# DMA and weight splits in order of need, masks on GpSimd, rows of x on ScalarE, and the eighth batch transposed ahead of the output product

## The diff under test

The five weights of the first attention are loaded and split one by one, and x is loaded by SyncE behind the context. GpSimd makes the masks, in place of VectorE. Three of the four value products stand ahead of the first transposes. ScalarE scales the first half of the rows of x for the first feed-forward part, in place of VectorE. The eighth batch of the attention is turned back ahead of the output product, and two steps of the ternary weights come later on VectorE. The output product is cut into pairs of batches, with other work between them. The numbers of filling matmuls change from 3 and 5 to 4 and 6. Declarations of semaphores are left out below.

```diff
-                3: [(2, k) for k in range(4)], 4: [(2, 4), (2, 5)], 6: [(3, k) for k in range(4)], 7: [(3, 4), (3, 5)]}
+                3: [(2, k) for k in range(4)], 4: [(2, 4), (2, 5)], 6: [(3, k) for k in range(4)]}
...
-ACT_NORMS = [(0, 0), (0, 1), (3, 0), (4, 0), (5, 0)]
+ACT_NORMS = [(0, 0), (0, 1), (2, 0), (3, 0), (4, 0), (5, 0)]
...
@@ -267,11 +267,19 @@
 
         @block.sync
         def _(sp):
-            sp.dma_start(w0[:, 0:W_Q, :, :], t["w0"][:, 0:W_Q]).then_inc(in_wkv, 16)
+            def load_w0(w):
+                sp.dma_start(w0[:, w, :, :], t["w0"][:, w]).then_inc(in_w[w], 16)
+
             for c in range(NC):
+                load_w0(W_K + c)
                 sp.dma_start(ct[:, :, cols(c)], t["ctx"][:, :, cols(c)]).then_inc(in_ctx[c], 16)
+            for c in range(NC):
+                s = slice(c * BPC, (c + 1) * BPC)
+                sp.dma_start(x[:, s, :], t["x"][:, s, :]).then_inc(in_x[c], 16)
+            load_w0(W_Q)
             sp.dma_start(cst[:, :], t["cst"]).then_inc(in_cst, 16)
-            sp.dma_start(w0[:, W_Q:, :, :], t["w0"][:, W_Q:]).then_inc(in_w0, 16)
+            load_w0(W_G)
+            load_w0(W_O)
             sp.dma_start(w1[:, :], t["w1"]).then_inc(in_w1, 16)
             for i in range(NG):
                 if i >= 1:
@@ -330,11 +338,22 @@
                     pool.wait_ge(nm_done, ACT_NORMS.index((i, c)) + 1)
                     pool.tensor_tensor(nb[:, s], nm[:, s], rs[:, s], ALU.mult).then_inc(rstd_ready[i], 1)
 
+            pool.wait_ge(in_mask, 32)
+            pool.wait_ge(ctx_lo, 1)
+            link(pool.tensor_copy(maskc[:, :], maskc8[:, :].bitcast(U8)))
+            link(pool.tensor_scalar(maskb[:, :], maskc[:, :], 1.0, BIG, ALU.subtract, ALU.mult))
+            for b in range(B):
+                ones = vp[:, b, 0:NH * (HD + 1)].rearrange("p (h d) -> p h d", d=HD + 1)[:, :, HD:HD + 1]
+                pool.tensor_copy(ones, maskc[:, b:b + 1, None].broadcast_to([P, NH, 1])).then_inc(masks_ready, 1)
             rstd(0)
 
-            pool.wait_ge(w0_hi, 1)
-            pool.tensor_tensor(w0l[:, :, :, :], w0[:, W_Q:, :, :], w0h[:, :, :, :].bitcast(F32),
-                               ALU.subtract).then_inc(w0_lo, 1)
+            def weights_low(w):
+                i = w - W_Q
+                pool.wait_ge(w0_hi, i + 1)
+                pool.tensor_tensor(w0l[:, i, :, :], w0[:, w, :, :], w0h[:, i, :, :].bitcast(F32),
+                                   ALU.subtract).then_inc(w0_lo, 1)
+
+            weights_low(W_Q)
             pool.wait_ge(in_cst, 16)
             pool.tensor_copy(sel[:, :, :], cst[:, C_SEL:C_SEL + B][:, :, None].broadcast_to([P, B, P])
                              ).then_inc(sel_ready, 1)
@@ -358,6 +377,9 @@
             for b in range(B):
                 masked_keys(b)
                 if b == 1:
+                    weights_low(W_G)
+                    weights_low(W_O)
+                    pool.wait_ge(w0_lo, 3)
                     masked_low_queries(0)
                     masked_low_queries(1)
             pool.wait_ge(w1_hi, 1)
@@ -423,26 +445,26 @@
             act.dma_start(maskr8[:, :], t["maskr"]).then_inc(in_mask, 16)
             act.wait_ge(pool_set, 1)
             preload(ACT.Copy)
-            act.wait_ge(in_wkv, 16)
             for c in range(NC):
-                s = slice(c * BPC, (c + 1) * BPC)
-                act.dma_start(x[:, s, :], t["x"][:, s, :]).then_inc(in_x[c], 16)
-
-            split_hi(wkvh[:, :, :, :], w0[:, 0:W_Q, :, :]).then_inc(wkv_hi, 1)
-            for c in range(NC):
+                act.wait_ge(in_w[W_K + c], 16)
+                split_hi(wkvh[:, W_K + c, :, :], w0[:, W_K + c, :, :]).then_inc(wkv_hi, 1)
                 act.wait_ge(in_ctx[c], 16)
                 split_hi(cth[:, :, cols(c)], ct[:, :, cols(c)]).then_inc(ctx_hi, 1)
             act.dma_start(gamma[:, :], t["gamma"]).then_inc(in_small, 16)
             act.dma_start(beta[:, :], t["beta"]).then_inc(in_small, 16)
-            act.wait_ge(in_w0, 16)
-            split_hi(w0h[:, :, :, :], w0[:, W_Q:, :, :]).then_inc(w0_hi, 1)
-            act.wait_ge(in_w1, 16)
-            split_hi(w1h[:, :], w1[:, 0:W1_SPLIT]).then_inc(w1_hi, 1)
-
-            for j in range(KT * NC):
-                c, hd = divmod(j, KT)
-                act.wait_ge(k_full, j + 1)
-                split_hi(kh[:, hd, cols(c)], bank[j]).then_inc(k_hi, 1)
+
+            def keys_high(c):
+                for hd in range(KT):
+                    act.wait_ge(k_full, c * KT + hd + 1)
+                    split_hi(kh[:, hd, cols(c)], bank[c * KT + hd]).then_inc(k_hi, 1)
+
+            def weights_high(w):
+                act.wait_ge(in_w[w], 16)
+                split_hi(w0h[:, w - W_Q, :, :], w0[:, w, :, :]).then_inc(w0_hi, 1)
+
+            keys_high(0)
+            keys_high(1)
+            weights_high(W_Q)
 
             def x_rows(b):
                 return x[:, b, :]
@@ -464,14 +486,20 @@
                     else:
                         split_hi(xth[:, e, cols(c)], bank[j]).then_inc(xt_hi[i], 1)
 
+            norm_rows(0, 0, x_rows)
+            norm_rows(0, 1, x_rows)
             act.wait_ge(in_small, 48)
-            for c in range(NC):
-                norm_rows(0, c, x_rows)
-            xt_high(0)
+            xt_high(0, [0])
+            xt_high(0, [1])
+            weights_high(W_G)
             for j in range(KT * NC):
                 c, hd = divmod(j, KT)
                 act.wait_ge(q_full, j + 1)
                 split_hi(qh[:, hd, cols(c)], bank[4 + j]).then_inc(q_hi, 1)
+                if j == 0:
+                    weights_high(W_O)
+            act.wait_ge(in_w1, 16)
+            split_hi(w1h[:, :], w1[:, 0:W1_SPLIT]).then_inc(w1_hi, 1)
 
             def gate_rows(r):
                 act.wait_ge(g_full, r + 1)
@@ -560,7 +588,7 @@
             xt_high(1, [1])
             scope1_over(act)
 
-            for j in range(H1 * NC):
+            def copy_keys1(j):
                 h, c = divmod(j, NC)
                 act.wait_ge(k1_full, j + 1)
                 act.activation(k1t[:, h, cols(c)], bank[j], ACT.Copy).then_inc(k1_done, 1)
@@ -578,8 +606,13 @@
                 act.wait_ge(f["acc_done"], k + 1)
                 act.activation(sq[:, u % 2, :], mid[:, 1 - u % 2, :], ACT.Square).then_inc(f["sq_done"], 1)
 
+            copy_keys1(0)
             slot0_copy(tern[:, 0, :], 0)
+            copy_keys1(1)
+            norm_rows(2, 0, x_rows)
             xt_high(2, [0])
+            copy_keys1(2)
+            copy_keys1(3)
             preload(ACT.Silu)
             xt_high(2, [1])
             act.wait_ge(f["acc_done"], 2)
@@ -662,24 +695,20 @@
                 dve.wait_ge(dve_chain, n[0])
 
 
-            dve.wait_ge(wkv_hi, 1)
-            dve.tensor_tensor(wkvl[:, :, :, :], w0[:, 0:W_Q, :, :], wkvh[:, :, :, :].bitcast(F32),
-                              ALU.subtract).then_inc(wkv_lo, 1)
             for c in range(NC):
+                dve.wait_ge(wkv_hi, c + 1)
+                dve.tensor_tensor(wkvl[:, W_K + c, :, :], w0[:, W_K + c, :, :], wkvh[:, W_K + c, :, :].bitcast(F32),
+                                  ALU.subtract).then_inc(wkv_lo, 1)
                 dve.wait_ge(ctx_hi, c + 1)
                 dve.tensor_tensor(ctl[:, :, cols(c)], ct[:, :, cols(c)], cth[:, :, cols(c)].bitcast(F32),
                                   ALU.subtract).then_inc(ctx_lo, 1)
 
-            dve.wait_ge(in_mask, 32)
-            dve.wait_ge(pool_set, 1)
-            link(dve.tensor_copy(maskc[:, :], maskc8[:, :].bitcast(U8)))
-            link(dve.tensor_scalar(maskb[:, :], maskc[:, :], 1.0, BIG, ALU.subtract, ALU.mult))
-            link(dve.tensor_scalar(maskr[:, :], maskr8[:, :].bitcast(U8), 1.0, BIG / STRIP, ALU.subtract, ALU.mult))
-            for b in range(B):
-                ones = vp[:, b, 0:NH * (HD + 1)].rearrange("p (h d) -> p h d", d=HD + 1)[:, :, HD:HD + 1]
-                dve.tensor_copy(ones, maskc[:, b:b + 1, None].broadcast_to([P, NH, 1])).then_inc(masks_ready, 1)
-            dve.wait_ge(in_cst, 16)
-            dve.tensor_copy(groupb[:, :], cst[:, C_GROUP:C_GROUP + P]).then_inc(masks_ready, 1)
+            def masks():
+                dve.wait_ge(in_mask, 32)
+                dve.tensor_scalar(maskr[:, :], maskr8[:, :].bitcast(U8), 1.0, BIG / STRIP, ALU.subtract,
+                                  ALU.mult).then_inc(rows_masked, 1)
+                dve.wait_ge(in_cst, 16)
+                dve.tensor_copy(groupb[:, :], cst[:, C_GROUP:C_GROUP + P]).then_inc(rows_masked, 1)
 
             def norm_stats(i, c, rows, eps, slope=1.0):
                 s = slice(c * BPC, (c + 1) * BPC)
@@ -736,9 +765,9 @@
             for c in range(NC):
                 dve.wait_ge(in_x[c], 16)
                 norm_stats(0, c, x_rows, EPS_RMS * EPS_LN, 1.0 + EPS_RMS)
-            for c in range(NC):
                 for hd in range(KT):
                     keys_low(c * KT + hd)
+            dve.wait_ge(masks_ready, B)
```

(73 more changed lines are left out.)

## The computation

```python
x = x + L0_xattn(layernorm(x), ctx, mask, norm_w, wq, wk, wv, wo, wg)
x = x + L0_ffn(layernorm(x), w_gate_up, w_proj)
x = x + L1_xattn(layernorm(x), ctx, ctx, Wh, wg_w, wo_w, gamma, beta)
x = x + L1_ffn(layernorm(x), packed weights and scales)

def L0_xattn(hidden, memory, mask, norm_w, wq, wk, wv, wo, wg):
    x = rmsnorm(hidden, norm_w)
    q, k, v = heads16(x @ wq.T), heads16(memory @ wk.T), heads16(memory @ wv.T)
    attn = softmax(where(mask, q @ k.T * 0.25, -inf))    # fully masked rows give 0
    return sigmoid(x @ wg.T) * (merge(attn @ v) @ wo.T)

def L0_ffn(x, w_gate_up, w_proj):    # ternary weights, groups of 64
    gate, up = split(x @ ternary(w_gate_up).T)
    return rms_norm(silu(gate) * up) @ ternary(w_proj).T
```

## The kernel as it stood

| | us |
|---|---|
| time, median of 3 runs | 359.34 (357.93 to 359.8) |
| profiled execution: time, span | 356.83, 355.0 |
| TensorE matmul busy | 319.2 (90%) |
| VectorE busy | 263.0 (74%) |
| ScalarE busy | 157.7 (44%) |
| GpSimd busy | 92.7 (26%) |
| mean granted TensorE clock | 0.986 |

### Profiler output for the unedited kernel

How to read it: one execution, slowest core, us unless ns; L and a number is a source line. 1 busy time by engine, 2 the same in 40 slices (tenths; PEclk the granted TensorE clock), 3 DMA queues, 4 the chain that set the end, 5 groups by cost and what they waited for, 6 DMA issues and landing times.

```text
span 355.0 us, 5950 instructions
## 1 busy us (share of the span) xinstructions
PE 319.2 (90%) x2234; PEld 265.8 (75%) x2234; DVE 263.0 (74%) x475; ACT 157.7 (44%) x236; POOL 92.7 (26%) x74
## 2 busy tenths in 40 slices
PE   7959887867597999999897998999999999999995
PEld 5748765545474788888785977888888888888884
DVE  1596999793959778789877978795867777776754
ACT  4653578999515454543744552231313131313130
POOL 1074452212003244444404020303122130404040
PEclk9969999999999999999999899999999999999999
DMA  7900022020005100000020000311112020200003
GB/s 227 379 3 1 0 91 90 2 89 4 0 2 141 39 1 0 0 0 3 0 87 4 0 3 0 89 29 62 51 40 69 20 86 3 88 1 0 0 0 120
DMA packets 7100, 16.15 MB, mean 45 GB/s; under 512 B 1064, under 2 KB 3240, under 8 KB 7080
## 3 DMA queue, kind: packets, MB, share of 16 engines
q1 hardware_dynamic: 5304, 14.69, 13.0%
q10 hardware_dynamic: 1776, 1.18, 1.2%
HBM read 14.82 MB, written 1.05 MB: 45 GB/s over the span
## 4 chain that ended last, share of the span: by engine, by line
PE 50%; issue 31%; DVE 9%; ACT 5%; POOL 4%; POOLq 0%; DVEq 0%; ACTq 0%
PE ps L1247 8%; PE ps L1243 8%; PE ps L1244 8%; PE ps L1259 4%; PE ps L1260 4%; PE ps L1262 4%; DVE mx L761 2%; PE ps L1001 2%; ACT xn L454 2%; PE ps L1013 2%; POOL rs L325 2%; PE ps L993 1%; PE ps L995 1%; PE ps L994 1%; PE ps L1358 1%
## 5 line engine op out<-in xcount | busy, mean ns | idle before, releaser
L874 DVE TENSOR_TENSOR mid<-ps,gact 128x512 f32<-128x512 f32 x48 | 33.1, 690 | 40.4 <-PE ps L1247 33.4
L650 ACT ACTIVATE gact<-ps 128x512 f32<-128x512 f32 x32 | 19.1, 597 | 90.8 <-PE ps L1247 90.8
L401 POOL TENSOR_TENSOR sll<-wf,slh 128x1536 fp32r<-128x1536 f32 x8 | 28.6, 3571 | 106.2 <-ACT slh L412 106.2
L1243 PE MATMUL ps<-xth,slh 128*128 128x512 f32 x128 | 50.7, 396 | 0.0
L1247 PE MATMUL ps<-xth,sll 128*128 128x512 f32 x128 | 50.7, 396 | 0.0
L1244 PE MATMUL ps<-xtl,slh 128*128 128x512 f32 x128 | 50.4, 394 | 0.0
L1259 PE MATMUL ps<-slh,hidh 128*128 128x256 f32 x128 | 36.2, 282 | 1.4 <-DVE hidl L880 1.3
L1262 PE MATMUL ps<-sll,hidh 128*128 128x256 f32 x128 | 36.2, 283 | 0.0
L1260 PE MATMUL ps<-slh,hidl 128*128 128x256 f32 x128 | 36.2, 282 | 0.0
L880 DVE TENSOR_TENSOR hidl<-mid,hidh 128x512 fp32r<-128x512 f32 x48 | 33.2, 693 | 1.7
L878 DVE CAST hidh<-mid 128x512 fp32r<-128x512 f32 x48 | 31.9, 664 | 1.6
(11 more groups left out here) (189 smaller groups left out, 749.5 us busy)
## 6 DMA issues: line engine op xcount, KB each, us to landing
packed<-in_packed SPq DMA_DIRECT2D x9, 384.0 KB
scl<-in_scl SPq DMA_DIRECT2D x9, 384.0 KB
traw<-in_tern SPq DMA_DIRECT2D x4, 768.0 KB, 4.3
w<-in_w SPq DMA_DIRECT2D x2, 768.0 KB, 9.7
ct<-in_ctx SPq DMA_DIRECT2D x2, 512.0 KB, 6.9
x<-in_x ACTq DMA_DIRECT2D x2, 512.0 KB, 12.8
out<-x SPq DMA_DIRECT2D x4, 256.0 KB, 2.3
w<-in_w SPq DMA_DIRECT2D x1, 512.0 KB, 4.0
```

Of the source, the lines that this page charges most:

```text
L401: pool.tensor_tensor(sll[:, slot, :, :], wf[:, :, :], slh[:, slot, :, :].bitcast(F32), ALU.subtract).then_inc(f["slot_ready"], 1)
L874: dve.tensor_tensor(mid[:, u % 2, :], bank[2 * (u % 2) + 1], gact[:, u % 2, :], ALU.mult).then_inc(f["pair_free"], 1)
L1243: pe.matmul(out, wts[0], xth[:, e, cols(c)], start=(e == 0), stop=False)
```

## Forecast, written ahead of the run

It took TensorE's waits for a normalization, in the head and in a second stretch before the feed-forward, as the bound. 359.34 - 7.1 - 4 = 348.2 us; it predicted 348.5 us, between 345 and 352.

## Timing with the edit

New time over old: 0.9679, so faster.

The changed kernel takes 347.14 us (median of 4 runs, 346.43 to 348.69) against 358.87 us of the kernel before (357.93 to 359.8): a ratio of 0.9679, with a 95% interval of 0.9636 to 0.9722. That is 11.7 us less, within the predicted range of 345 to 352.

The account below looks back on a forecast made before the run.

Parts of the forecast that it names:

- the transfer of x, issued late, bounds the head: Head: VectorE gets the first rows of x only at 17.16 us, as ScalarE issues that transfer behind other waits; TensorE idles.
- TensorE is bound by its own stream behind that: Head, with x early: fill to 9.31 us, then key products 5.6, value products 5.8, two transposes, ending about 22.6 us.
- The gain of 7.1 us: Head: the query product, at 29.82 us before, starts some 7.1 us earlier.
- the maxima and exponentials only shift: Behind the query product: maxima and exponentials keep their order and only move earlier; no gain of their own.
- The 4 us of the second stretch: From the output product's 2.91 us wait to the first feed-forward product, at 115.41 us before: 4 us gained, an estimate.
- the sum of 348.2 us: Whole kernel: 359.34 us less 7.1 for the head and 4 for the second stretch.
- the two weight steps: Second stretch, VectorE: two steps of 0.96 us ahead of the low half the output product awaits move behind; within the 4 us.
- The eighth batch ahead of the product: Second stretch: transposed in formerly idle time, so the product's second half waits less; within the 4 us, no own size.
- Scaling rows of x on ScalarE: Second stretch: this scaling passes from VectorE to ScalarE; listed within the 4 us, no own size.
- The way to no gain: GpSimd: ten masks at 1.5 us each delay the normalization 4 us, eating the second gain; time stays 359 us; same 0.03.

## Afterwards

### Why the prediction was right, and where its terms were off

The main cause of the 11.7 us is in the order of the first 20 us: TensorE no longer waits for normalized rows of x ahead of the query product, which starts at 23.09 us in place of 29.57. Of these 6.5 us, 4.3 are the wait itself. About 2 are the work right behind it, which ran at a lower granted clock before: eight transposes took 1.6 us up to the next matmul, where they now take 0.8, and thirteen value products behind them followed each other at 0.21 us, where they now do at 0.12. In the profiled executions the head gives 6.4 us, the stretch between the attention and the first feed-forward product 4.0, and the stages between and behind them keep their length (58.0 and 239.6 us).

**That the transfer of x, issued late, bounds the head** was right, but not enough. With x put back on ScalarE's queue in the changed kernel, the time rose by 5.8 us to 352.95. With x alone moved in the kernel before, it fell by only 2.4 us, to 355.72: ScalarE still split the other weights ahead of the keys, these landed 3.1 us later with x ahead of them, and it scaled the rows only from 20.14 us. With these splits moved behind the keys as well, it fell to 353.77 us, and the query product started at 25.04 us. Counted from the first key product, which comes with the context, between 9.88 and 10.82 us in the executions shown, x alone gives 1.8 of the head's 6.3 us and both orders 5.1; the last 1.2 were not divided further. The two orders work together; with either alone TensorE still waits 2 to 3 us for scaled rows. The prediction named the first and passed over the second, though the rows of ScalarE were there to be read.

**That TensorE is bound by its own stream behind that** was right: it is busy for 7.50 of the 7.50 us from 16 to 23.5 us, and the granted clock is 1.00 in place of 0.76 from 16 to 30 us before. The gain of 7.1 us that it put on the head was too large by 0.6, from two readings. It let the keys start at 9.31 us, with the end of the filling matmuls; they start at 9.88 us, because the low part of the context is ready only at 9.74 us. In the kernel before they had started at 10.04 us for the same reason, which could be read there, and the new order does not bring the context earlier by more than about 0.15 us (its first split starts at 7.42 us, before at 7.57). And it took 29.82 us for the start of the query product from the chain, where the timeline has 29.57. Its terms behind the start were right: keys, values and two transposes were to take 13.2 us, and took 13.2 (9.88 to 23.09). By its own numbers they end at 22.5 us, where it says 22.6; from 29.82 us that would have been a gain of 7.3 and not 7.1.

**That the maxima and exponentials only shift** was right in the two profiled executions: 57.97 us before and 58.01 after.

**The 4 us of the second stretch** were an estimate with no sum behind it, so that it is in part luck that the two profiled executions show just that, 20.75 and 16.71 us. They seem to understate what the change is worth. With this stretch alone put back, the changed kernel took 352.62 us, 5.5 more, and the stretch 22.01 us; in the kernel before with x moved alone, and with x and ScalarE's splits moved, the old stretch took 22.30 and 22.05 us. In the run with the stretch put back TensorE waited the same 2.91 us as in the kernel before, then ran at a granted clock of 0.74, where the profiled execution of the kernel before had 1.00. That this makes the difference between the 11.7 us of the medians and the 10.4 us of the profiles fits in size (22.0 less 20.75), but no profile of the kernel before itself shows it. The other executions of the kernel before point the same way: at a mean granted clock of 0.989 they took 356.5 to 357.7 us, at 0.976 or less 358.2 to 360.6, and the profiled one took 356.83 at 0.986. If so, the sum of 348.2 us came near the measured 347.14 with the term of the head too large by 0.6 us and that of the second stretch too small by some 1.3, which is luck; it also started from 359.34, the median of three runs, where four give 358.87.

**Of its parts**, the two weight steps count for 1.6 us: put back alone, they let the output product start that much later and made the stretch 2.8 us longer, the other 1.2 us behind it at a granted clock of 0.83 to 0.85; the kernel took 350.33 us, 3.2 more. The eighth batch ahead of the product counts for 2.1 us: put back alone, the kernel took 349.37 us, 2.2 more, at a clock of 1.00 in the stretch. Scaling rows of x on ScalarE, which the prediction listed as a help, shows no gain: from the work right behind the output product to the first feed-forward product it is 7.3 us before (108.14 to 115.41) and 7.6 us after (97.42 to 104.99), and ScalarE takes 2.08 us for the four batches where VectorE took 1.38. It was not run alone, and the copies and filling matmuls around it changed too, so that its own share stays open.

**The way to no gain, that the masks on GpSimd hold up the first power**, did not happen: the ten operations ran from 9.87 to 13.06 us, 3.2 us in place of the 15 that it took (1.5 us each, which no row showed: eight of the ten are copies, which took 0.21 us each but for the first), and GpSimd then waited 1.20 us for the variance.

### What to carry to other kernels

When a transfer comes too late, follow its data through every engine up to the one that waits: here the transfer and ScalarE's queue held the same rows, and moving one without the other gave 2.4 of the 4.5 us that both gave. Work that nobody waits for, such as the last steps of weights needed much later, belongs behind the operation that feeds TensorE, and a small product that starts a long chain belongs ahead of a large one that is ready at the same time. A stretch with a wait of TensorE should be priced from more than one execution, since the clock behind the wait may differ.

### What was not expected of the hardware

The granted clock fell at different places in kernels whose work there is the same. Behind the same wait of 2.91 us it was 1.00 in the profiled execution of the kernel before and 0.74 with the old stretch put back, where the stretch was 1.3 us longer. In the attention the changed kernel had 0.75 from 53.6 to 59.6 us, while the same stage of the kernel before had 1.00, and yet both took 58.0 us; ScalarE was busy for 6.00 of these 6.00 us. Where the clock fell further, the stage was longer: 58.9 us with 0.53 over 6 us, with x alone moved, and 59.5 us with 0.55, with the old second stretch put back.

VectorE and GpSimd lengthened each other's operations. From the timeline of the kernel before, and then of the kernel after:

```profile
13.38 0.22 DVE L682 CAST groupb<-cst 128x128 bf16<-128x128 f32 x1
```
```profile
10.81 2.25 POOL L347 COPY vp<-maskc 128x16 f32<-128x16 f32 x8
...
10.94 1.23 DVE L703 TENSOR_TENSOR ctl<-ct,cth 128x1024 fp32r<-128x1024 f32 x1 [0.60 <-ACT cth L434]
```
```profile
24.57 3.00 POOL L353 TENSOR_TENSOR w0l<-w,w0h 128x512 fp32r<-128x512 f32 x2 [1.59 <-ACT w0h L434]
...
26.34 1.32 DVE L711 CAST groupb<-cst 128x128 bf16<-128x128 f32 x1
```

The same cast of 128x128 took 0.22 us alone and 1.32 us beside GpSimd's split of weights, and it ended 0.09 us behind that split (27.66 and 27.57 us). With x put back on ScalarE's queue, GpSimd was idle at the cast, and it took 0.22 us in the changed order too. Not every operation is held up: VectorE's conversion of the mask rows right ahead of the cast took 0.68 us beside GpSimd's split, and 0.69 in the kernel before. The first of the eight copies on GpSimd, which ran beside VectorE's split of the context, took 1294 ns, the shortest 207. The Trainium skill, page "SBUF — State Buffer", section "SBUF: two separate sides", states that these two engines share a pair of ports, which VectorE takes in a two-port mode or, against a GpSimd operation that reads SBUF, with two inputs there; whichever starts first holds it for its whole instruction while the other is blocked. The trace agrees in the ends: the cast ends with GpSimd's operation, and the lengthened copy (12.10 us) with VectorE's (12.17). It does not agree in the order of the copy, which by the profile began 0.13 us ahead of VectorE's split. Neither delay lay on the path here, as the first score product followed the query product at 28.93 us.
